# Normalized rows turned by transposing transfers instead of TensorE products

## The diff under test

`xhat` is no longer turned on TensorE. ScalarE computes each tile's normalization twice, into f32 `xhat` and straight into the f16 high part of `x_parts`; GpSimd subtracts the two for the low part; and SyncE's queue issues for each tile of 128 tokens one transposing transfer of 128 x 384 f16 (high and low parts side by side) into `x_cols`, 128 x 3 x 512. The rows of the fc1 weights are laid out to match, and fc1 keeps five products. The turns of `m_ps` lose the two xt steps. ScalarE's patch sums now write their copy back into the ring buffer itself. Slot offsets move by 0 to 4.

```diff
-HALVE, SUM = -38, -35
-U_SLOT, UT_SLOT, W_SLOT, VAR_SLOT, PN_SLOT, PT_SLOT = -19, -18, -16, -15, -14, -12
+HALVE, SUM = -39, -36
+U_SLOT, UT_SLOT, W_SLOT, VAR_SLOT, PN_SLOT, PT_SLOT = -19, -18, -16, -15, -13, -9
 H2_SLOTS, STAT2_SLOT = (26, 28), 32
-XHAT_SLOTS, XT_SLOTS = (32, 33), (37, 39)
-FC1_SLOTS = (42, 43, 44, 49, 50, 52)
+XHAT_SLOTS, XT_SLOTS = (33, 34), (34, 36)
+FC1_SLOTS = (42, 43, 44, 49, 50, 51)
 FC2_SLOTS = (46, 48, 53, 56)
-V_SLOT, AV_SLOT = 5, 8
+V_SLOT, AV_SLOT = 6, 9
...
+            def columns(n):
+
+                b, i = divmod(n, 2)
+                sp.wait_ge(x_parts_set, n + 1)
+                wait(sp, fc1_full, MT * b)
+                for k in (2 * i, 2 * i + 1):
+                    sp.dma_start_transpose(x_cols[:, :, k * TP:(k + 1) * TP],
+                                           x_parts[:, k, :, :].rearrange("p a e -> p (a e)")).then_inc(x_cols_in[b % 2], 16)
...
+                found = block_in(s, XT_SLOTS)
+                if found is not None:
+                    columns(2 * found[0] + found[1])
...
+            def x_low(n):
+                b, i = divmod(n, 2)
+                pool.wait_ge(xhat_set, n + 1)
+                k = slice(2 * i, 2 * i + 2)
+                p.tensor_tensor(x_parts[:, k, 1, :], xhat[:, k, :], x_parts[:, k, 0, :], ALU.subtract).then_inc(x_parts_set, 1)
...
+                found = block_in(s - 1, XHAT_SLOTS)
+                if found is not None:
+                    x_low(2 * found[0] + found[1])
...
-                    ins = a.activation(unused[:, c, :], x_ring[:, n % RING, c * PIX:(c + 1) * PIX], ACT.Copy,
+                    pixels = x_ring[:, n % RING, c * PIX:(c + 1) * PIX]
+                    ins = a.activation(pixels, pixels, ACT.Copy,
                                        accum_out=pooled[:, b % 2, i // 2, k:k + 1])
...
-                        wait(act, xt_full, 2 * b)
+                        wait(act, x_parts_set, 2 * b)
                         wait(act, cls_out, class_dmas(b))
+                        wait(act, x_cols_in[(b - 1) % 2], 16 * NT * ((b + 1) // 2))
                     for k in (2 * i, 2 * i + 1):
-                        ins = a.activation(xhat[:, k, :], h2_tok[:, b % H2_RING, k * EMB:(k + 1) * EMB], ACT.Identity,
-                                           bias=shift2[:, k:k + 1], scale=rstd2[:, k:k + 1])
+                        for dst in (xhat[:, k, :], x_parts[:, k, 0, :]):
+                            ins = a.activation(dst, h2_tok[:, b % H2_RING, k * EMB:(k + 1) * EMB], ACT.Identity,
+                                               bias=shift2[:, k:k + 1], scale=rstd2[:, k:k + 1])
                     ins.then_inc(xhat_set, 1)
-                found = block_in(s, XT_SLOTS)
-                if found is not None:
-                    b, i = found
-                    act.wait_ge(xt_full, 2 * b + i + 1)
-                    if i == 0:
-                        wait(act, fc1_full, MT * b)
-                    a.activation(x_hi[:, i, :], m_ps[:, 0:BT], ACT.Copy).then_inc(x_hi_set, 1)
...
-            def x_columns(n):
-                b, i = divmod(n, 2)
-                pe.wait_ge(xhat_set, 2 * b + 2)
-                for k in range(NT):
-                    o = m_ps[:, k * TP:(k + 1) * TP]
-                    x = xhat[:, k, 64:EMB] if i == 0 else xhat[:, k, 0:128]
-                    ins = nc.tensor.transpose(o, x, ident32[:, :])
-                ins.then_inc(xt_full, 1)
...
-                pe.wait_ge(x_lo_set, 2 * b + 2)
+                pe.wait_ge(x_cols_in[b % 2], 16 * NT * (b // 2 + 1))
...
-                parts = [(w1_hi, 0, x_hi[:, 1, :]), (w1_lo, 0, x_hi[:, 1, :]), (w1_hi, 1, x_hi[:, 0, :]), (w1_lo, 1, x_hi[:, 0, :]),
-                         (w1_hi, 2, x_lo[:, :])]
-                for i, (w, k, x) in enumerate(parts):
-                    ins = mm(o, w[:, k, m * 128:(m + 1) * 128], x, start=i == 0,
+                parts = [(w1_hi, 0), (w1_lo, 0), (w1_hi, 1), (w1_lo, 1), (w1_hi, 2)]
+                for i, (w, k) in enumerate(parts):
+                    ins = mm(o, w[:, k, m * 128:(m + 1) * 128], x_cols[:, k, :], start=i == 0,
                              stop=i == len(parts) - 1)
...
-            def x_low(n):
-                b, i = divmod(n, 2)
-                dve.wait_ge(x_hi_set, n + 1)
-                if i == 0:
-                    wait(dve, fc1_full, MT * b)
-                    v.tensor_tensor(x_lo[:, :], m_ps[:, 0:BT], x_hi[:, 0, :], ALU.subtract).then_inc(x_lo_set, 1)
-                else:
-                    dve.wait_ge(x_lo_set, n)
-                    v.tensor_tensor(x_hi[0:64, 0, :], m_ps[0:64, 0:BT], x_hi[0:64, 1, :], ALU.subtract).then_inc(x_lo_set, 1)
```

More of the change, by code:

```diff
@@ L169, in m_turns @@
             turns.append((what, block_at(s, offset)))
-    for what, offsets in (("h2", H2_SLOTS), ("xt", XT_SLOTS)):
-        found = block_in(s, offsets)
-        if found is not None:
-            turns.append((what, 2 * found[0] + found[1]))
+    found = block_in(s, H2_SLOTS)
+    if found is not None:
+        turns.append(("h2", 2 * found[0] + found[1]))
     return turns
@@ L249, in vit_tower_kernel @@
         x_ring = sb("x_ring", [128, RING, HCH * PIX], F32)
-        unused = sb("unused", [TP, HCH, PIX], F16)
         pooled = sb("pooled", [TP, 2, NT, NCH], F32)
@@ L275, in vit_tower_kernel @@
         xhat = sb("xhat", [128, NT, EMB], F32)
-        x_hi = sb("x_hi", [128, 2, BT], F16)
-        x_lo = sb("x_lo", [128, BT], F16)
+        x_parts = sb("x_parts", [128, NT, 2, EMB], F16)
+        x_cols = sb("x_cols", [128, 3, BT], F16)
         gelu32 = sb("gelu32", [128, GELU_RING, BT], F32)
@@ L364, in vit_tower_kernel @@
         xhat_set = sem("xhat_set")
-        xt_full = sem("xt_full")
-        x_hi_set = sem("x_hi_set")
-        x_lo_set = sem("x_lo_set")
+        x_parts_set = sem("x_parts_set")
+        x_cols_in = [sem("x_cols_in0"), sem("x_cols_in1")]
         fc1_full = sem("fc1_full")
@@ L419, in load_weights @@
             def load_weights():
-                for dst, src in ((w1_raw[:, 0, :], d["w1_t"][0:128, :]), (w1_raw[0:64, 1, :], d["w1_t"][0:64, :]),
-                                 (w1_raw[64:128, 1, :], d["w1_t"][128:EMB, :]), (w1_raw[:, 2, :], d["w1_t"][64:EMB, :]),
+                for dst, src in ((w1_raw[:, 0, :], d["w1_t"][0:128, :]), (w1_raw[0:64, 1, :], d["w1_t"][128:EMB, :]),
+                                 (w1_raw[64:128, 1, :], d["w1_t"][0:64, :]), (w1_raw[:, 2, :], d["w1_t"][64:EMB, :]),
                                  (w2_raw[:, :, :], d["w2_t"].rearrange("(m p) n -> p m n", p=128)),
@@ L577, in patch_sums @@
                     wait(act, u_tok_set, b - 1)
-                    wait(act, x_summed, halves_before(n, True))
                 for c in range(first, first + ACT_SUMS):
                     k = (n % 2) * HCH + c
-                    ins = a.activation(unused[:, c, :], x_ring[:, n % RING, c * PIX:(c + 1) * PIX], ACT.Copy,
+                    pixels = x_ring[:, n % RING, c * PIX:(c + 1) * PIX]
+                    ins = a.activation(pixels, pixels, ACT.Copy,
                                        accum_out=pooled[:, b % 2, i // 2, k:k + 1])
@@ L862, in fc2 @@
                 ins.then_inc(fc2_full, 1)
-            products = {"h2": h2_rows, "xt": x_columns, "ut": u_columns, "w": w_rows, "pt": p_columns}
-            emptied = {"h2": h2_set, "xt": x_lo_set, "ut": u_stack_set, "w": w_set, "pt": p_stack_set}
+            products = {"h2": h2_rows, "ut": u_columns, "w": w_rows, "pt": p_columns}
+            emptied = {"h2": h2_set, "ut": u_stack_set, "w": w_set, "pt": p_stack_set}
             for s in range(FIRST_SLOT, LAST_SLOT):
@@ L1009, in split_weights @@
                                             ALU.mult, ALU.subtract))
-                step(v.scalar_tensor_tensor(w1_lo[64:128, 1, :], w1_raw[64:128, 1, :], WSCALE, w1_hi[64:128, 1, :],
+                step(v.scalar_tensor_tensor(w1_lo[0:64, 1, :], w1_raw[0:64, 1, :], WSCALE, w1_hi[0:64, 1, :],
                                             ALU.mult, ALU.subtract))
-                step(v.memset(w1_lo[0:64, 1, :], 0.0))
+                step(v.memset(w1_lo[64:128, 1, :], 0.0))
                 step(v.tensor_scalar(w2_hi[:, :, :], w2_raw[:, :, :], WSCALE, None, ALU.mult))
@@ L1117, in _ @@
                     h2_stats(2 * found[0] + found[1])
-                found = block_in(s - 1, XT_SLOTS)
-                if found is not None:
-                    x_low(2 * found[0] + found[1])
                 found = fc2_at(s, 1)
@@ L1175, in _ @@
                 dve.wait_ge(out_done[i], 16 * ((NBLK + 1 - i) // 2))
-            dve.wait_ge(xt_full, 2 * NBLK)
+            dve.wait_ge(x_parts_set, 2 * NBLK)
             for a in range(NATOM):
```

## The program it belongs to

```python
h = _L0_tok_ref(x, channel_weights)                 # 16x16 sums of 12 channels, times 12x192
h = h + _L0_attn_ref(_layernorm(h, axis=-1), W_attn, b_attn)      # 12 heads, causal, relu scores
h = h + _L0_ffn_ref(_layernorm(h, axis=-1), fc1_w, fc1_b, fc2_w, fc2_b, ...)
# inside _L0_ffn_ref:
cls_tokens = x[:, :NCLS]
patch_tokens = x[:, NCLS:]
patch_out = gelu(patch_tokens @ fc1_w.T + fc1_b, approximate=False) @ fc2_w.T + fc2_b
```

## Baseline

| | |
|---|---|
| time, median of 3 runs | 1515.09 us (1514.32 to 1515.47) |
| the profiled execution's own time | 1513.93 us |
| its span | 1512.1 us |
| TensorE / VectorE / ScalarE / GpSimd busy | 91 / 84 / 76 / 72 % |
| DMA queue q1: MB, share of 16 engines' span | 339.56, 66.6% |
| mean granted TensorE clock | 0.99 |

### Profiler output for the unedited kernel

The page is one execution under the profiler, slowest core; times in us unless marked ns, Lnnn a source line. Parts: engine busy times, 40 slices in busy tenths (PEclk is TensorE's granted clock), DMA queues, the critical chain, the costliest instruction groups (busy, mean ns, idle before and its releaser), DMA issues.

```text
span 1512.1 us, 49035 instructions
## 1 busy us (share of the span) xinstructions
PE 1378.7 (91%) x17854; PEld 1050.2 (69%) x17854; DVE 1276.7 (84%) x2751; ACT 1152.0 (76%) x3152; POOL 1094.0 (72%) x1132
## 2 busy tenths in 40 slices
PE   7177999999999999999999999999999999999978
PEld 3145677777777777777777777777777777787667
DVE  2889998999989989989899999999999989887242
ACT  1257888878888888988888888888898888876531
POOL 3565978878778888787887977888788787753410
PEclk9988999999999999999999999999999999999999
DMA  7677776777777767777677777776777877660010
GB/s 257 266 291 258 240 259 226 250 250 247 250 242 258 267 231 248 251 258 267 229 245 249 254 256 239 236 268 235 249 251 245 273 232 245 241 189 19 23 53 16
DMA packets 89892, 342.70 MB, mean 227 GB/s; under 512 B 9897, under 2 KB 37559, under 8 KB 89336
## 3 DMA queue, kind: packets, MB, share of 16 engines
q1 hardware_dynamic: 89656, 339.56, 66.6%
HBM read 318.48 MB, written 19.86 MB: 224 GB/s over the span
## 4 chain that ended last, share of the span: by engine, by line
PE 52%; DVE 20%; issue 13%; ACT 12%; POOL 2%; DMA 1%; DVEq 0%; ACTq 0%; SPq 0%; POOLq 0%
PE f_ps L688 25%; PE y_ps L688 11%; PE s_ps L688 6%; DVE st L1032 5%; DVE g_stack L1026 4%; DVE pooled L1058 3%; PE g_ps L688 3%; ACT unused L581 2%; DVE st L1038 2%; PE k_ps L688 2%; ACT xhat L646 2%; PE m_ps L688 2%; ACT gelu L568 2%; ACT hid L569 2%; DVE y_t L1048 2%
## 5 line engine op out<-in xcount | busy, mean ns | idle before, releaser
L479 POOL TENSOR_TENSOR x_ring<-x_ring 128x768 f32<-128x768 f32 x294 | 533.4, 1820 | 41.1 <-DMA x_ring<-in_x 40.5
L1032 DVE SCALAR_TENSOR_TENSOR st<-s_ps,mask_k 128x392 f32<-128x392 f32 x768 | 424.8, 553 | 38.2 <-PE s_ps L688 37.5
L532 POOL TENSOR_TENSOR hid<-gelu,hid 128x512 f16<-128x512 f32 x294 | 339.3, 1162 | 42.4 <-ACT hid L569 42.3
L688 PE MATMUL f_ps<-w_hi,hid 128*128 128x192 f16 x2352 | 322.9, 246 | 0.7 <-issue 0.6
L688 PE MATMUL f_ps<-w_lo,hid 128*128 128x192 f16 x1176 | 289.2, 246 | 0.0
L560 ACT ACTIVATE g_hi<-g_ps 128x392 f16<-128x392 f32 x384 | 190.4, 496 | 116.1 <-PE g_ps L688 114.6
L1058 DVE TENSOR_REDUCE pooled<-x_ring 128x6 f32<-128x768 f32 x294 | 275.4, 939 | 2.9 <-POOL x_ring L479 2.8
L1026 DVE SCALAR_TENSOR_TENSOR g_stack<-g_hi,neg_lo,g_ps 128x392 f16<-128x392 f16 x384 | 234.5, 611 | 33.7 <-ACT g_hi L560 33.0
L688 PE MATMUL s_ps<-g_stack,p_stack 128*128 128x196 f16 x1536 | 254.0, 251 | 9.6 <-DVE st L1032 8.6
L581 ACT ACTIVATE unused<-x_ring 128x256 f16<-128x256 f32 x588 | 236.3, 409 | 3.7 <-DMA x_ring<-in_x 3.7
L688 PE MATMUL f_ps<-x_hi,w_hi 128*128 128x512 f16 x588 | 223.9, 381 | 4.5 <-ACT hid L569 4.1
(11 more groups left out here) (173 smaller groups left out, 2283.8 us busy)
## 6 DMA issues: line engine op xcount, KB each, us to landing
x_ring<-in_x SPq DMA_DIRECT2D x392, 768.0 KB, 5.8
out<-o_tok SPq DMA_DIRECT2D x49, 384.0 KB, 7.3
x_ring<-in_a_in_t SPq DMA_DIRECT2D x2, 1440.0 KB, 12.1
cx<-xhat SPq DMA_DIRECT2D x124, 4.5 KB
ch<-h_tok SPq DMA_DIRECT2D x124, 4.5 KB
a_out_early<-in_a_out_t SPq DMA_DIRECT2D x1, 1440.0 KB, 18.4
a_out_late<-in_a_out_t SPq DMA_DIRECT2D x1, 1440.0 KB, 20.2
y_t<-in_gate SPq DMA_DIRECT2D x1, 1152.0 KB, 6.1
```

The costliest lines, as they stand in the source:

```text
L479: p.tensor_tensor(w[:, :, 0:PIX // 2], w[:, :, 0:PIX // 2], w[:, :, PIX // 2:PIX], ALU.add).then_inc(x_halved, 1)
L532: p.tensor_tensor(hid[:, b % 2, 1, m, :], gelu32[:, n % GELU_RING, :], hid[:, b % 2, 0, m, :], ALU.subtract).then_inc(hid_set, 1)
L688: return nc.tensor.matmul(o, lhs_t, rhs, start=start, stop=stop)
L1032: v.scalar_tensor_tensor(st0[:, s % S0_RING, :], s_ps[s % 2][:, 0:2 * TOK], 0.0, mask_k0[:, :], ALU.max, ALU.mult).then_inc(relu0_set, 1)
```

## Forecast, written ahead of the run

The prediction took TensorE, 95% busy in the steady part, as the bound. Removing its transposes was worth 73 us over 49 blocks, of which 50 us were taken as gained, with transfers hidden: 1465 us, range 1435 to 1540.

## Timing with the edit

The kernel now needs 16.2% more time.

The kernel after takes 1762.32 us (median of 4 runs, 1758.09 to 1763.23) against 1515.24 us before in the same comparison: ratio 1.1624, 95% interval 1.1605 to 1.1642. It is 247 us slower.

A forecast was written before the change was run, and what follows sets the result against it.

The forecast's parts named there:

- Six slots, about 10 us, lie between the second pair and the first fc1: Slot table of a block: about 10 us lie between the second pair of transposing transfers and the first fc1.
- Up to about 1.2 us for each transfer they hold back nothing: DMA engines, a quarter of the block free (some 6.8 us): four transposing transfers up to about 1.2 us each cost nothing.
- The rival at 1750 us: Transfers hold DMA engines 3 us or more each, 12 us beside 20.3 us of loads: DMA-bound, input ring dry; slower 0.20.
- The 50 us taken as gained: Whole kernel: 50 us of TensorE's 73 us counted as gain, since waits between four nearly equally busy engines take some back.
- GpSimd's subtraction: GpSimd gains two subtractions of 384 columns a block, estimated at 0.87 us each, +1.7 us a block.
- ScalarE's added work: ScalarE loses two copies of 0.60 us and gains four normalizations of 0.54 us, +1.0 us a block.
- TensorE as the binding engine: Steady part: TensorE sets the pace, busy 95%, and still leads after the change at 25.7 less 1.2 us a block.
- its worth of 73 us: f32 transposes removed from TensorE, with waits before them and their weight loads: 1.5 us a block, 73 us for 49 blocks.

## Looking back

### Why the prediction was wrong

The forecast was 1465 us (1435 to 1540), faster with a chance of 0.75. The kernel takes 1762.32 us. The main cause is that each block's four transposing transfers stand between the last fc1 product of one block and the first of the next, since `x_cols` has one copy: with two copies, and otherwise only a buffer of the last stage moved to make room, the kernel took 1617 us, 145 us less. Point by point:

- **"Six slots, about 10 us, lie between the second pair and the first fc1": this step failed.** The step set aside that much time for the four transfers of a block, which are issued two by two. It read when their turn comes in the slot table, 34 and 36, and not when they may start. The diff's own `wait(sp, fc1_full, MT * b)` ties the first pair to the previous block's last fc1 chunk, which has slot 51 of its block, and so slot 35.3 of this one (768 slots for 49 blocks are 15.7 a block). The trace shows the first issue 0.1 us after that chunk ends, then 10.2 us until the last issue ends, of which 3.7 us are the class-row transfers at 0.7 us each in the same queue, and 1.8 us until the next block's first fc1 product starts. These 12.1 us had been 8.9 us in the kernel before, and the block became 32.1 us, where it had been 27.2 us.
- **"Up to about 1.2 us for each transfer they hold back nothing": the wrong measure.** The price was sought in time on the DMA engines. That is small: queue q1 was active 60.8% of 1756.2 us against 66.6% of 1512.1 us, 61 us more for 196 transfers, 0.31 us each. With two copies the queue was active 69.9% of 1615.3 us, which makes 0.62 us for each transfer, and the kernel was faster. (The room of 1.2 us is also too small by the prediction's own numbers: a block of 26.2 us less 20.3 us of loads leaves 1.5 us for each of four.) The price is latency in a loop: 1.25 us of issue each in SyncE's queue against 0.64 us for a plain transfer of the same bytes. With plain transfers in their place, all else equal, the kernel took 1627 us, 135 us less. The Trainium skill, page "Advanced Engine Details and Errata", section "X-Bar Transpose (TRN2)", says that transposing transfers are as fast as regular ones, at 350 to 400 GB/s. In the queue's active time the trace agrees that the two kinds cost the same: it rose by 0.31 us for each transposing transfer and by 0.28 us for each plain one at the same waits (65.4% of 1625.2 us). In the issue it does not agree, 1.25 us against 0.64 us. The rate, estimated as 98 KB over that active time, is 317 GB/s with one copy and only 158 GB/s with two, below the page's range both times. The page "VectorE: DVE Perf Modes" of the Trainium skill, section "The three transpose paths", gives 390 ns for a 128x128 transpose of 16 bit on TensorE and 1309 ns through the DMA; here the f32 one on TensorE took 273 ns (median) and 1.25 us was the issue alone of a transfer of three such squares.
- **The rival at 1750 us came near the time by another mechanism, which is luck.** It had the DMA engines overrun at 3 us for each transfer and the block DMA-bound. Their share fell from 0.75 to 0.67; what was scarce was neither bandwidth nor an engine.
- **The 50 us taken as gained: the term failed too, by itself.** With no transfers at all the kernel took 1566 us, 49 us above the kernel before, not 50 us below. GpSimd's subtraction was sized rightly (0.87 us estimated, 0.92 us measured). ScalarE's added work was even smaller than the forecast 1.0 us a block: its busy time rose from 1152.0 to 1181.0 us, 0.6 us a block. But both were weighed as a share of the block. ScalarE's normalizations lie together: eight normalizations in two adjacent slots, 3.9 us with the value copies between them, ahead of the gelu that frees TensorE's PSUM bank. TensorE's wait for it rose from 5.8 us to 49.6 us in 900 us. Without the second normalization, and without transfers, the kernel took 1501 us and that wait was 16.5 us. With the slot offsets of before, and without transfers, it took 1548 us, so the moved slots are 18 us of the 49 us.
- **TensorE as the binding engine: right in what was removed, but its worth of 73 us was over-sized.** The sum counts 5.9 us of idle time before the weight loads, which run beside the products; the products' busy time alone is 61 us (41.0 us over 33 blocks, for 49). Even with transfers and second normalization both left out, only 15 us of the 73 us came in. GpSimd was then busy 90% of the time (271 us of the 300 us from 800 us on) and TensorE 94%. Which wait kept the rest is not settled.

What adds up: 49 us for the engines' work and slots; 51 us more for the transfers where they have two copies; 145 us more for the single copy. The same in each block, by the fc1 products between 500 and 1350 us (us, means):

| kernel | between fc1 of two blocks | fc1's six chunks | block |
|---|---|---|---|
| before | 8.9 | 18.3 | 27.2 |
| the change without transfers | 9.0 | 19.1 | 28.1 |
| the change with two copies | 9.7 | 19.2 | 28.9 |
| the change with plain transfers | 10.1 | 19.3 | 29.4 |
| the change | 12.1 | 20.0 | 32.1 |

The rest of the change lengthens the chunks, by 0.8 us; the transfers add 3.1 us between the blocks, and 0.9 us in the chunks. A wait of SyncE for fc1 without the transfers behind it costs nothing (1565 us against 1566 us), so the wait by itself does not hold the input loads back enough to matter. How the 51 us, and the 145 us, split between TensorE's wait for the columns and the input loads that stand behind the transfers in the queue was not separated: GpSimd's wait for input was 122 us in 900 us after the change, 62 us with two copies and 13 us without transfers.

### What to carry to other kernels

Before moving a step from a busy engine to a transfer, list what its first instruction waits for and who waits for its last: if both ends are products of the same engine and the buffer has one copy, the whole latency, issue times included, enters every block, whatever the DMA share says. A schedule table says when a turn comes, not when its inputs are there. And added work is to be placed on the engine's timeline, not on its share: here 0.6 us a block more on ScalarE, ahead of the instruction that frees a PSUM bank, went with 44 us more of waiting on TensorE in 900 us of the kernel without transfers. That the same work elsewhere would cost less is argued from this wait; no run moved it.

### What the hardware showed

A transposing transfer of 128 x 384 f16 took SyncE's queue 1.25 us to issue (1.18 us at least), a plain one of the same bytes 0.64 us. The DMA queue was active 0.31 us longer for each transposing and 0.28 us for each plain one. The figure is not fixed: with two copies of the columns it was 0.62 us. A class-row transfer of 4.5 KB took the queue 0.68 us to issue, more than an input load of 768 KB (0.42 us, medians).

TensorE's granted clock, 0.99 in the mean before, was 0.93 after and 0.97 with two copies. In the kernel after, the fc1 products have a median of 379 ns and the longest take 634 ns. Stretches during TensorE's wait for the columns, just behind it and later show it (window and length, then busy us and instructions of TensorE, its weight loads, VectorE, ScalarE and GpSimd, then clock, DMA share, GB/s):

```profile
1032.00:1036.40 4.40, 0.49 (x10) 0.28 (x6) 3.75 (x9) 1.11 (x4) 2.40 (x4) 1.00 0.37 110
1036.40:1039.00 2.60, 2.58 (x13) 1.35 (x14) 0.82 (x2) 1.14 (x2) 0.00 (x0) 0.69 0.95 279
...
1044.00:1056.00 12.00, 11.16 (x179) 8.79 (x168) 9.52 (x20) 11.29 (x32) 11.46 (x14) 1.00 0.75 259
```

TensorE was busy 0.49 of 4.4 us, and the clock in the next 2.6 us was 0.69 in the mean, so for part of them it ran at 1.2 GHz and not 2.4 GHz; from 1044 us on it was 1.00 again. A mean of 0.93 over 1756 us means some 250 us at the lower level, against some 30 us at 0.99 before. Part of the loss that the loop causes is this, since fc1's first products run in just those stretches; how much was not separated.
